# Mix products in pairs, a recurrence read in four column quarters, and four more heads made ahead of the attention

### What does this kernel compute?

```python
sx = jnp.concatenate([state[:, 1:2] - xa[:, :1], xa[:, :-1] - xa[:, 1:]], axis=1)
xxx = jnp.tanh((xa + sx * maa_x) @ maa_w1).reshape(b, l, 5, DM)        # DM = 32
xxx = jnp.einsum('blfd,fde->blfe', xxx, maa_w2)
xm = xa[:, :, None] + sx[:, :, None] * (maa_stack + xxx)
xk, xw, xv, xr, xg = (xm[:, :, j] for j in range(5))
...
def step(s, rkvw):
    r_t, k_t, v_t, w_t = rkvw
    a = k_t[..., :, None] * v_t[..., None, :]
    out = jnp.einsum('bhi,bhij->bhj', r_t, u * a + s)
    s = a + w_t[..., :, None] * s
    return (s, out)
...
m = og.mean(-1, keepdims=True)                                         # per head of 16
va = ((og - m) ** 2).mean(-1, keepdims=True)
og = ((og - m) / jnp.sqrt(va + 1e-05)).reshape(b, l, e) * gn_w + gn_b
x1 = x + og * g @ Wo.T
...
logits = jnp.einsum('bqhk,bthk->bhqt', qh, kh) / scale
weights = jax.nn.softmax(logits, axis=-1)
ctx = jnp.einsum('bhqt,bthk->bqhk', weights, vh).reshape(b, q_len, H * K)
return ctx @ wo + bo
```

### What was edited?

The five mix products are issued as (0, 1), (2, 3) and (4), the two of a pair alternating chunk by chunk, each in its own 32 rows of the array and its own pair of banks.

```diff
+    MIX_B = [[psum[:, first + c // 2, (c % 2) * N:(c % 2) * N + N] for c in range(C)] for first in (0, 4, 0, 6, 0)]
-        def mix_product(n):
...
+        def mix_products(*some):
+            for c in range(C):
+                for n in some:
+                    if c % 2 == 0 and n in (2, 4):
+                        pe.wait_ge(mix_scaled, C * (n - 2) + c + 2)
+                    elif c % 2 == 0 and n == 3:
+                        pe.wait_ge((k_out, v_out)[c // 2], 3)
+                    f = MIXES[n]
+                    if f < 4:
+                        mm = nc.tensor.matmul(MIX_B[n][c], mix2[DM * f:DM * f + DM, c * P:c * P + P],
+                                              th[DM * f:DM * f + DM, :], start=True, stop=True)
+                    else:
+                        mm = nc.tensor.matmul(MIX_B[n][c], mix2g[:, c * P:c * P + P], th_g, start=True, stop=True)
+                    if c % 2:
+                        mm.then_inc(mix_mm[n], 1)
...
-        mix_product(0)
+        mix_products(0, 1)
         head_part(s.early_key, 2, 1)
         for n, f in enumerate(MIXES):
-            if n + 1 < len(MIXES):
-                mix_product(n + 1)
+            if n == 1:
+                mix_products(2, 3)
+            elif n == 2:
+                mix_products(4)
```

```diff
-                for j in range(2):
-                    mm = nc.tensor.matmul(READ_B[c % 2], sel_r[:, 2 * q + j, :], pair_of(states, p - READ_LAG)[:, j, :],
-                                          start=q == 0 and j == 0, stop=q == PC - 1 and j == 1)
-                mm.then_inc(read_mm, 1)
+                if q == 1:
+                    pe.wait_ge(diag_ready, c + 1)
+                    nc.tensor.matmul(READ_B[c % 2], s.ident, og[:, c, :], start=False, stop=False)
+                for b in range(JQ):
+                    mm = nc.tensor.matmul(READ_B[c % 2][b * QUAD:b * QUAD + QUAD, :], sel_r[:, q, :],
+                                          pair_of(states, p - READ_LAG - 1 + b // 2)[:, b % 2, :],
+                                          start=q == 0, stop=q == NJ - 1)
+                mm.then_inc(read_mm, 2)
...
-            done = chunk_behind(p, OWN_LAG)
-            if done is not None:
-                own_term(done)
-            done = chunk_behind(p, CENTER_LAG)
-            if done is not None:
-                gn_center(done)
```

```diff
-NE = 16
-PRE_SLOTS = 12
-RECUR_HEADS = range(3, 12)
-MADE_IN = (range(18, 23), range(26, HEADS))
+NE = 20
+PRE_SLOTS = 18
+RECUR_HEADS = range(3, 16)
+MADE_IN = (range(22, 26), range(29, HEADS))
...
-           (((16, 17), (0, 0, 0, 0, 2, 6)), ((23, 24, 25), (1, 1, 2, 1, 2, 5)), ((), (0,) * 6))]
+           (((20, 21), (0, 0, 0, 0, 2, 6)), ((26, 27, 28), (1, 1, 2, 1, 2, 5)), ((), (0,) * 6))]
...
-LOAD_BESIDE = {5 + i: PACED + i for i in range(len(EARLY) - PACED)}
-UNIT_BESIDE = {20: 0, 26: 1}
+LOAD_BESIDE = {3 + 2 * i: PACED + i for i in range(12)}
+UNIT_BESIDE = {27: 0, 29: 1}
```

```diff
+    def prepare_table(act, function):
+        act.wait_ge(words_cleared, 1)
+        nc.scalar.activation(idle_words[:, 1:2], idle_words[:, 0:1], function)
...
         def head(g):
             query(g)
+            make_halves(halves_made(g))
+            if g % H == 0:
+                open_sums(g // H)
+            if g % H >= 3:
+                output(g - 3)
             if g % H:
                 turn_probs(g - 1)
-            else:
-                open_sums(g // H)
-            if g % H >= 2:
-                output(g - 2)
             score(g)
-            if g % H:
-                context(g - 1)
-            make_halves(halves_made(g))
+            if g % H >= 2:
+                context(g - 2)
```

More of the change, by code:

```diff
@@ L37 @@
 JQ = 4
+QUAD = P // JQ
 NJ = RS // JQ
@@ L95 @@
 HALVES_AT = spread_halves()
[L98 to L104, removed]
+EARLY = ([(("k", 0), 1, 0), (("v", 0), 1, 1), (("k", 1), 6, 0)] + [(("r", W_V, half), 2, half) for half in range(2)]
+         + [(("v", 1), 6, 1)] + [(("r", n, half), slot, half) for n, slot in ((W_K, 3), (W_R, 7), (W_G, 4)) for half in range(2)]
+         + [((kind, pair), slot, half) for pair, slot in ((2, 8), (3, 9), (4, 0)) for half, kind in enumerate("kv")]
+         + [(("r", W_O, half), 5, half) for half in range(2)]
+         + [((kind, pair), slot, half) for pair, slot in ((5, 1), (6, 2), (7, 3), (8, 4), (9, 6))
+            for half, kind in enumerate("kv")]
+         + [(("r", n, half), slot, half) for n, slot in ((W_FK, 7), (W_FR, 8), (W_FV, 9)) for half in range(2)])
 FIRST_EARLY = 2 * RING
 PACED = FIRST_EARLY + 2
-LOAD_BESIDE = {5 + i: PACED + i for i in range(len(EARLY) - PACED)}
-UNIT_BESIDE = {20: 0, 26: 1}
+LOAD_BESIDE = {3 + 2 * i: PACED + i for i in range(12)}
+UNIT_BESIDE = {27: 0, 29: 1}
 SLOT_LOADS = [sum(slot == i and half == 1 for _, slot, half in EARLY) for i in range(RING)]
@@ L148, with homes @@
 UNIT_AT = {unit: n for n, unit in enumerate(UNITS)}
+def homes():
+    home, tenant = [], {}
+    for n, unit in enumerate(UNITS):
+        slot = n if n < RING else min(tenant, key=lambda i: (LAST_STEP[UNITS[tenant[i]]], tenant[i]))
+        home.append((slot, tenant.get(slot), 1 + sum(at == slot for at, *_ in home)))
+        tenant[slot] = n
+    return home
+HOMES = homes()
 def split_steps():
@@ L207, in weights_and_keys @@
     k_bias = sb("k_bias", [P, HEADS])
+    idle_words = sb("idle_words", [P, 2])
     v_bias = sb("v_bias", [P, 2 * K], F32R)
@@ L286, in wait_raw @@
     def wait_raw(eng, n):
-        eng.wait_ge(raw_loaded[n % RING], 16 * (n // RING + 1 + SLOT_LOADS[n % RING]))
+        slot, _, times = HOMES[n]
+        eng.wait_ge(raw_loaded[slot], 16 * (times + SLOT_LOADS[slot]))
     def load_unit(sp, n):
-        if n >= RING:
-            wait_user(sp, UNITS[n - RING])
+        slot, tenant, _ = HOMES[n]
+        if tenant is not None:
+            wait_user(sp, UNITS[tenant])
         else:
-            for unit in [u for u, slot, _ in EARLY if slot == n][-2:]:
+            for unit in [u for u, at, _ in EARLY if at == slot][-2:]:
                 wait_user(sp, unit)
-        sp.dma_start(raw[n % RING][:, :], w_in[len(EARLY) + n]).then_inc(raw_loaded[n % RING], 16)
+        sp.dma_start(raw[slot][:, :], w_in[len(EARLY) + n]).then_inc(raw_loaded[slot], 16)
     def split_high(act, kind, number):
@@ L300, in split_high @@
             wait_raw(act, n)
-            nc.scalar.activation(w_high[n % RING][:, :], raw[n % RING][:, :], ACT.Copy).then_inc(w_hi, 1)
+            slot = HOMES[n][0]
+            nc.scalar.activation(w_high[slot][:, :], raw[slot][:, :], ACT.Copy).then_inc(w_hi, 1)
     def split_low(dve, kind, number):
@@ L360, in parts @@
     def parts(unit):
-        return w[UNIT_AT[unit] % RING]
+        return w[HOMES[UNIT_AT[unit]][0]]
     def key(pe, u, half):
@@ L448, in recurrent_programs @@
     x, const, PARTS = s.x, s.const, s.PARTS
-    ones_e, ones_head, mean_head = const[:, 0, :], const[:, 1, :], const[:, 2, :]
+    ones_e, ones_head, center_head = const[:, 0, :], const[:, 1, :], const[:, 2, :]
     vec = sb("vec", [P, NVEC, C])
-    heads = sb("heads", [P, C * RH + E])
+    heads = sb("heads", [P, RH + P])
     small = sb("small", [P, SMALL_ALL])
@@ L464, in recurrent_programs @@
     og = s.og
-    mix1 = early_sb("mix1", [P, C, 5 * DM])
+    with ExitStack() as stack:
+        mix1, td1, td2 = [stack.enter_context(nc.sbuf_tensor(name, shape, F32)) for name, shape in
+                          (("r_mix1", [P, C, 5 * DM]), ("r_td1", [P, C, DD]), ("r_td2", [DD, E]))]
+    v_rep = [early_sb(f"v_rep{i}", [P, 2, N]) for i in range(REP_RING)]
     mix2 = early_sb("mix2", [P, E])
     mix2g = early_sb("mix2g", [DM, E])
[L469 to L472, removed]
+    sel_r = early_sb("sel_r", [P, NJ, QUAD])
     xa = early_sb("xa", [P, C, GB, L + 1])
@@ L515, in recurrent_programs @@
     mix_const_loaded, sel_loaded = sem("mix_const_loaded"), sem("sel_loaded")
-    v_stored = [sem(f"v_stored{i}") for i in range(2)]
+    v_stored = [sem(f"v_stored{i}") for i in range(C)]
     v_repeated = [sem(f"v_repeated{i}") for i in range(REP_RING)]
@@ L521, in recurrent_programs @@
     t_prev, t_shifted, mix_in = sem("t_prev"), sem("t_shifted"), sem("mix_in")
-    rank_mm, rank_tanh, mix_mm, mix_scaled, mixed = (
-        sem("rank_mm"), sem("rank_tanh"), sem("mix_mm"), sem("mix_scaled"), sem("mixed"))
+    rank_mm, rank_tanh, mix_scaled, mixed = sem("rank_mm"), sem("rank_tanh"), sem("mix_scaled"), sem("mixed")
+    mix_mm = [sem(f"mix_mm{n}") for n in range(5)]
     proj_mm, proj_out = s.proj_mm, sem("proj_out")
@@ L544, in recurrent_programs @@
     AHEAD = 2
-    OWN_LAG, MEAN_LAG, CENTER_LAG, VAR_LAG = 4, 7, 7, 11
-    RECUR_PRODUCTS = [C * (3 + 2 * len(RECUR_HEADS)) * p // NP for p in range(NP + 1)]
+    MEAN_LAG, VAR_LAG = 7, 11
+    PRODUCTS = C * (3 + 2 * len(RECUR_HEADS))
+    RECUR_PRODUCTS = [min(PRODUCTS, PRODUCTS * max(p - AHEAD, 0) // NP) for p in range(NP + READ_LAG + 1)]
     def recur_outs(u):
@@ L553, in recur_outs @@
```

(136 more changed lines are left out.)

52 lines of the change are left out of this document (21 added, 31 removed).

### What does the profiler show before the change?

One profiled execution on the slowest core, in us unless ns is written; L12 is line 12 of the kernel. 1 busy time (PEld: TensorE's weight loads), 2 busy tenths in 40 slices (PEclk: granted clock), 3 DMA queues, 4 the chain that ended last, 5 costly groups with the idle time before them and its releaser, 6 DMA issues.

```text
span 480.6 us, 7419 instructions; the slowest of 8 cores (471.9 to 480.6 us)
## 1 busy us (share of the span) xinstructions
PE 446.1 (93%) x2802; PEld 395.2 (82%) x2802; DVE 295.9 (62%) x575; ACT 211.8 (44%) x517; POOL 0.3 (0%) x5
## 2 busy tenths in 40 slices
PE   6999999759988999999999999898999998889996
PEld 4867888547766688888999999886999998879996
DVE  3642288569999448445666666585576764366553
ACT  1523213001112236516566567656576655266661
POOL 0000000000000000000000000000000000000000
PEclk8898999889999999999999999999999999899999
DMA  7999656874543000152135163160363426204301
GB/s 196 321 322 326 197 135 147 217 200 160 153 152 117 1 12 34 44 176 87 45 124 185 45 221 131 64 213 30 89 217 90 165 100 213 94 2 136 129 0 45
DMA packets 20962, 64.11 MB, mean 133 GB/s; under 512 B 2368, under 2 KB 3264, under 8 KB 20800
## 3 DMA queue, kind: packets, MB, share of 16 engines
q1 hardware_dynamic: 20928, 63.65, 42.0%
HBM read 62.59 MB, written 1.05 MB: 132 GB/s over the span
## 4 chain that ended last, share of the span: by engine, by line
PE 71%; DVE 13%; DMA 7%; ACT 4%; issue 3%; SPq 0%; DVEq 0%; ACTq 0%
PE psum L1397 15%; PE psum L1343 12%; PE psum L909 10%; DMA r_v_rep<-v_home 6%; PE psum L390 4%; PE psum L374 3%; PE psum L1360 3%; PE psum L405 3%; PE psum L421 3%; PE psum L1379 3%; DVE r_sx L756 2%; PE psum L1369 2%; PE psum L918 2%; DVE r_m L756 2%; PE psum L927 2%
## 5 line engine op out<-in xcount | busy, mean ns | idle before, releaser
L306 DVE TENSOR_TENSOR w_lo<-raw,w_hi 128x1024 fp32r<-128x1024 f32 x64 | 77.0, 1218 | 6.2 <-ACT w_hi L301 5.2
L301 ACT ACTIVATE w_hi<-raw 128x1024 fp32r<-128x1024 f32 x64 | 66.0, 1058 | 3.5 <-DMA raw<-in_weights 3.5
L1397 PE MATMUL psum<-a_c_hi,w_hi 128*128 128x256 f32 x192 | 56.5, 294 | 6.5 <-DVE a_c_lo L310 4.6
L1343 PE MATMUL psum<-a_h_hi,w_hi 128*128 128x256 f32 x192 | 55.1, 287 | 1.9 <-DVE a_h_lo L310 1.5
L1397 PE MATMUL psum<-a_c_hi,w_lo 128*128 128x256 f32 x192 | 54.1, 282 | 0.0
L1397 PE MATMUL psum<-a_c_lo,w_hi 128*128 128x256 f32 x192 | 54.0, 281 | 0.0
L1343 PE MATMUL psum<-a_h_hi,w_lo 128*128 128x256 f32 x192 | 53.8, 280 | 0.0
L1343 PE MATMUL psum<-a_h_lo,w_hi 128*128 128x256 f32 x192 | 53.8, 280 | 0.0
L1169 ACT ACTIVATE a_prob<-psum,a_neg_max 128x128 f32<-128x128 f32 x64 | 22.9, 363 | 54.1 <-DVE a_neg_max L1251 54.1
L1397 PEld LDWEIGHTS psum<-a_c_hi,w_hi 128*128 128x128 f32 x192 | 36.3, 189 | 10.1 <-issue 10.1
L1343 PEld LDWEIGHTS psum<-a_h_hi,w_hi 128*128 128x128 f32 x192 | 36.2, 189 | 4.2 <-DVE a_h_lo L310 2.5
(11 more groups left out here) (177 smaller groups left out, 934.4 us busy)
## 6 DMA issues: line engine op xcount, KB each, us to landing
raw<-in_weights SPq DMA_DIRECT2D x80, 512.0 KB, 4.4
whole<-in_weights SPq DMA_DIRECT2D x16, 512.0 KB, 16.2
r_v_rep<-v_home SPq DMA_DIRECT2D x32, 256.0 KB
r_sel_r<-in_sel_r SPq DMA_DIRECT2D x1, 1024.0 KB, 19.9
x<-in_x SPq DMA_DIRECT2D x1, 512.0 KB, 6.3
r_ctx<-in_ctx SPq DMA_DIRECT2D x1, 512.0 KB, 6.9
out<-x SPq DMA_DIRECT2D x2, 256.0 KB, 2.1
v_home<-r_gate SPq DMA_DIRECT2D x1, 384.0 KB, 4.8
```

The lines of the kernel that those rows point to most:

```text
L301: nc.scalar.activation(w_high[n % RING][:, :], raw[n % RING][:, :], ACT.Copy).then_inc(w_hi, 1)
L306: nc.vector.tensor_tensor(w_low[n % RING][:, :], raw[n % RING][:, :], w_high[n % RING][:, :].bitcast(F32), ALU.subtract).then_inc(w_lo, 1)
L1343: mm = nc.tensor.matmul(dst, wp[a][:, off + c * P:off + c * P + P], src[b][:, c, :], start=c == 0 and i == 0, stop=c == C - 1 and i == len ...
L1397: mm = nc.tensor.matmul(out_bank(c), wp[a][:, PIECE + c * P:PIECE + c * P + P], src[b][:, :], start=False, stop=last and c % 2 == 1 and i ...
```

### How long did it take before?

| | before |
|---|---|
| median of 3 runs | 484.01 us (483.69 to 486.53) |
| profiled execution | 482.48 us, span 480.6 us |
| PE busy | 446.1 us (93%) |
| VectorE (DVE) busy | 295.9 us (62%) |
| ScalarE (ACT) busy | 211.8 us (44%) |
| GpSimd (POOL) busy | 0.3 us |
| bytes moved | 64.11 MB |
| chain that ended last, by engine | PE 71%, DVE 13%, DMA 7%, ACT 4% |

### What did the forecast say?

VectorE was to pace the recurrence, with PE near its old load, and PE to be the attention's chain. Gains of 8 + 3 + 11 + 4 + 2 + 4 = 32 us gave 452 us, range 440 to 466 us.

### Faster or slower?

The edit saved 6.6% of the run time.

With the change the kernel takes 452.85 us, median of four runs (450.49 to 454.26), beside 484.51 us for the kernel before in four; the ratio is 0.9336, with a 95% interval of 0.9286 to 0.9386.

What follows compares the result with a forecast made beforehand.

Steps and rivals of the forecast that it cites:

- Four heads leave the attention, 11 us: In the attention: 16 halves of 0.71 us go, nearly all on PE, which is the chain there; 11 us.
- The later context and output products, 2 us: In the attention: issuing context and output products later should hide some short waits; 2 us.
- Tables loaded ahead, 4 us: Activation tables loaded ahead take about three loads of 1.28 us off the chain; 4 us.
- Two mix products disappear, 4 us: Two of the five mix products, 1.92 us each, disappear if a pair runs side by side; 4 us.
- Fewer waits for repeated values, 8 us: In the recurrence: weight loads beside every second pair win 8 of VectorE's 11 us of idle for repeated values.
- Own terms and centring off VectorE, 3 us: In the recurrence: the own terms and the centring, twice 1.6 us, leave VectorE; 3 us.
- The quarters of the read run side by side, and make room for four heads: In the recurrence: PE's reads fall from 27.5 to some 7 us, four more heads cost about 15, PE stays near its load.

Runs made afterwards that it cites:

- 16 early heads: Against the kernel after: 16 heads made early in place of 20, with slots and places of eight loads following; ratio 0.959 (0.9511 to 0.9668).
- old order: Against the kernel after: attention instructions back to context one head behind, output two, key and value halves at head's end; ratio 0.959 (0.9516 to 0.9663).

### Why was the prediction right in the sum and wrong in two steps?

The forecast was 452 us and the kernel takes 452.85. That the sum comes within 1 us is luck: terms that were too large and one that was much too small cancel.

**The main cause** is the attention, where the two layers went from 206.5 to 186.9 us: 19.5 of the 31.9 us of span; the stretch that ends with the recurrence gave 12.8. Two parts make the 19.5 us together, four more heads made ahead of it and the new order of its products:

| both layers, us | 16 early heads | 20 early heads |
|---|---|---|
| old order | 206.45 (kernel before) | 198.44 |
| new order | 204.05 | 186.94 (kernel after) |

The kernels other than the one before share the rest of the change, so a step from that one holds the rest too; each number is one profile's. The new order without the heads gives 2.4 us, the heads without the new order 8.0, both 19.5. The difference is all in the second layer: in the first the new order is worth 4.7 us with 16 heads and 5.0 with 20, in the second it costs 2.3 us with 16 and gives 6.5 with 20. With 16 heads TensorE waits there for the low parts of two weights, 5 us, and then runs for three microseconds at a granted clock of 0.58; with 20 those waits are gone, and in the head looked at no gap between the products is left. How much of the 5 us comes from making keys and values directly behind the query, which belongs to the new order, was not tried alone.

Point by point:

- *Four heads leave the attention, 11 us.* Right in mechanism; 8.0 us in the old order and 17.1 in the new. The forecast priced the products only, not what they waited for, and counted the heads as free in the recurrence, where they took 4.2 us.
- *The later context and output products, 2 us.* This step failed, mis-sized by a factor of almost six: with the old order put back the layers took 11.5 us longer, and the kernel's ratio to the one before went from 0.934 to 0.959. TensorE counted as nearly always busy in the attention, and the forecast took that for little to win. But the busy time hid waits: a head with half a key took 5.10 us in the old order and 4.65 in the new, and over both layers TensorE was busy 187.65 us in the old order and 178.93 in the new, for the same products. The Trainium skill warns of it, page "Perfetto Trace Analysis", section "Identifying the Most-Contended Engine": TensorE's busy share is no good measure of how near it is to its limit. These traces agree, with 93% busy before and 94% after. Putting the order back also moved the products for keys and values to the end of each head, so the 11.5 us are those of the whole order and not of the later context and output products alone.
- *Tables loaded ahead, 4 us.* This step failed: without them the layers took 0.3 us more and the ratio was 0.9309, not above 0.9336. Loads of 1.28 us did stand in the chain, but beside the one looked at, the square root's ahead of the first layer, TensorE had about as long to run (two halves and the variance sum), so that the chain only went over to TensorE; and the load of the exponential's table, moved to the end of the turn, stands in the chain there.
- *Two mix products disappear, 4 us.* Right for TensorE: four took 4.25 us in two pairs, where one took 1.92, so 3.4 us went, though the first pair ran at a granted clock of 0.81. For the time no effect was seen: with the pairs issued one after the other the products took 6.38 us, but the last read came no later (121.9 and 122.2 us after the first rank product), and the ratio was 0.9355 with an interval 2.5% wide.
- *Fewer waits for repeated values, 8 us.* Right in kind: VectorE's wait went from 11.0 to 3.4 us, and with a load beside every pair it was 12.8 us and the recurrence 5.8 us longer, so 9.4 us of waiting were worth 5.8.
- *Own terms and centring off VectorE, 3 us.* Their rows are gone; it wasn't tried alone.
- *The quarters of the read run side by side, and make room for four heads.* Right, though not for a quarter of the price: 0.57 us for four products, where full-width ones took 1.73, so sixteen reads come to 9.1 us where the forecast had 7. With full-width products TensorE was busy for 83.00 of 83.00 us and the last read came 9.6 us later in the trace, the ratio 5.4 us. But the room was not free: with 16 heads the recurrence was 4.2 us shorter.

Not in the forecast at all: 1.7 us lost between the last read and the attention, where a fall of the granted clock cost 2.7 us (below), and 1.9 us won ahead of the first rank product, a stretch that took anything from 22.1 to 24.5 us in kernels with the change.

### What carries over to other kernels?

An engine that shows as 94% busy can still have much to give: follow its products one by one from start to start, since records that overlap hide short waits, before a new order is priced at "some waits". Moving work out of a stretch and reordering what stays gave 19.5 us here, where alone they gave 2.4 and 8.0, so neither is to be dropped because it gave little alone. And a load or a table that stands in the chain gives back only as much as the next longest way beside it leaves: look for what would stand there instead.

### What did the runs show of the hardware?

TensorE's granted clock fell in the feed-forward products of the kernel after, on all eight cores: to 0.81 on cores 4 to 7, and on cores 0 to 3 to a mean of 0.85 to 0.88 from 173 to 184 us. Core 5 of it (stretch, then busy time and count of PE, PEld, DVE, ACT, POOL, granted clock, DMA share, GB/s):

```profile
173.00:178.00 5.00, 5.00 (x25) 4.41 (x24) 4.91 (x11) 4.00 (x6) 0.00 (x0) 1.00 0.35 108
178.00:184.00 6.00, 6.00 (x24) 5.09 (x24) 4.25 (x7) 3.76 (x6) 0.00 (x0) 0.81 0.28 87
184.00:190.00 6.00, 6.00 (x24) 5.08 (x24) 0.00 (x0) 1.87 (x5) 0.00 (x0) 0.81 0.00 0
```

The engine had been busy without a gap since 155.7 us. The kernel before had 1.00 in the same products on all its cores, and the kernel without the tables, on another chip, too:

```profile
180.00:186.00 6.00, 6.00 (x30) 5.28 (x29) 1.75 (x2) 2.81 (x5) 0.00 (x0) 1.00 0.21 79
```

The 94 instructions of these products in the chain took 23.00 us for 20.30. They took 23.00 in all four kernels tried on the second chip and 20.30 in both on the third. Why the clock fell here and not there was not tried. The same level stands elsewhere: 0.81 from 22 to 36 us and from 64 to 74 us of the kernel after, and from 41.7 to 50.5 us of the kernel before, where 32 instructions took 8.79 us in place of 7.10. The Trainium skill, page "TensorE: Matmul & The Clock Gate", section "Seeing it yourself", names a peak-current limiter that takes a whole die to 13/16 of the clock, 0.8125. The 0.81 fits it, but cores 0 to 3 were back at 1.00 from 184 us while their products went on without a gap, and no run here shows the limiter itself.

After an idle stretch it fell further: with 16 early heads TensorE waited 2.5 us for a weight at 338 us, and then had 0.58 for three microseconds (the lower of its two levels, 1.2 GHz, would be 0.5 throughout), in which twelve products took 2.52 us and not 1.43:

```profile
341.00:344.00 3.00, 3.00 (x18) 3.00 (x17) 0.66 (x1) 0.00 (x0) 0.00 (x0) 0.58 0.00 0
```

So a short wait was paid for twice, once in waiting and once in the products behind it. The kernel before shows the lower level outright at the end of its second attention layer, 0.50 from 411 to 414 us, behind a stretch in which TensorE was busy for 3.46 of 6 us.
